# Attention scores contracted over half of the array, and row maxima taken over two banks at once

### What does this kernel compute?

```python
q = (x @ Wq + bq).reshape(B, S, H, Dh)
latent = x @ Wl + bl
k = (latent @ Wk + bk).reshape(B, S, H, Dh)
v = (latent @ Wv + bv).reshape(B, S, H, Dh)
scores = jnp.einsum('bihd,bjhd->bhij', q, k) * SCALE
attn = jax.nn.softmax(scores, axis=-1)
out = jnp.einsum('bhij,bjhd->bihd', attn, v).reshape(B, S, D)
```

### What does the change do?

All four groups get a stack of their own with 2 heads in each 64-row half, so that each score product contracts over 64 rows, those of the half in which its head lies. The order of the row tiles is such that most neighbouring score products lie in opposite halves. Two PSUM banks become one tile, and from unit 1 on one reduction of VectorE takes the maxima of two key halves over both banks. The stacks of groups 2 and 3 no longer lie in reused memory, so two copies on ScalarE go, and their loads come earlier; the loads of a group are cut in two halves, twice as many transfers of half the size. The run-ahead of the row tiles is 36 plus 2 in each of the first 5 bursts, where it was 37 plus 1 in each of the first 9.

```diff
+PH = GH // 2
 SPLIT_ROWS = 3 * DH
+STACK_LOADED = 16 * 3 * 2
...
-ROW_BANK, COL_BANK, OUT_BANK = (0, 1, 5, 7), (2, 3, 4), 6
+ROW_BANK, COL_BANK, OUT_BANK = (0, 1, 4, 5), (2, 3, 7), 6
 BURSTS = TT
 MAX_TILES = (TT // IB) * GH * IB
-AHEAD = MAX_TILES + 5
-CATCH_UP = 9
+AHEAD = MAX_TILES + 4
+CATCH_UP = 5
...
-FIRST_ROWS, FIRST_ROW_BANK = MAX_TILES // IB, (0, 1, 4, 5)
-
-LATE_BURST, LATE_COL_BANK = 53, (5, 7)
+FIRST_ROWS = MAX_TILES // IB
+
+LATE_BURST, LATE_COL_BANK = 53, (4, 5)
...
-        qs = sb("q_stack", [P, 2, GH, TOKENS], F16)
-        ks = sb("k_stack", [P, 2, GH, TOKENS], F16)
+        qs = sb("q_stack", [P, GROUPS, PH, TOKENS], F16)
+        ks = sb("k_stack", [P, GROUPS, PH, TOKENS], F16)
...
-        late_words = {2: xT_both[:].bitcast(F32).rearrange("p a c n -> p (a c n)"), 3: r2[:, 2048:4096]}
-        k_stack = [ks[:, 0], ks[:, 1]] + [late_words[g].bitcast(F16).rearrange("p (h n) -> p h n", h=GH)
-                                          for g in (2, 3)]
...
-        bank = [ctx.enter_context(nc.psum_tensor(f"bank{k}", [P, NB], F32)) for k in range(8)]
+        bank01 = ctx.enter_context(nc.psum_tensor("bank01", [P, 2, NB], F32))
+        bank2, bank3 = [ctx.enter_context(nc.psum_tensor(f"bank{k}", [P, NB], F32)) for k in (2, 3)]
+        bank45 = ctx.enter_context(nc.psum_tensor("bank45", [P, 2, NB], F32))
+        bank6, bank7 = [ctx.enter_context(nc.psum_tensor(f"bank{k}", [P, NB], F32)) for k in (6, 7)]
+        bank = [bank01[:, 0], bank01[:, 1], bank2, bank3, bank45[:, 0], bank45[:, 1], bank6, bank7]
+        row_banks = [bank01, bank45]
...
-            return flat.rearrange("p (a h d) -> p a d h", h=GH, d=DH)
+            return flat.rearrange("p (b h d) -> p b d h", h=PH, d=DH)
...
         def load_group(eng, g, which, loaded=None, tokens=slice(0, TOKENS)):
             sources = (qT_hi, qT_lo, qT_hi) if which == "q" else (kT_hi, kT_hi, kT_lo)
-            stack = qs[:, g % 2] if which == "q" else k_stack[g]
-            rows = slice(HALF * (g % 2), HALF * (g % 2 + 1))
-            for part in range(3):
-                at = HALF * (g // 2) + DH * part
-                eng.dma_start(stack[at:at + DH, :, tokens], sources[part][rows, g // 2, tokens])\
-                   .then_inc(loaded or (q_loaded if which == "q" else k_loaded)[g], 16)
+            stack = (qs if which == "q" else ks)[:, g]
+            for half in range(2):
+                rows = slice(HALF * (g % 2) + BLOCK * half, HALF * (g % 2) + BLOCK * (half + 1))
+                for part in range(3):
+                    at = HALF * half + DH * part
+                    eng.dma_start(stack[at:at + DH, :, tokens], sources[part][rows, g // 2, tokens])\
+                       .then_inc(loaded or (q_loaded if which == "q" else k_loaded)[g], 16)
...
-            at = HALF * (g // 2) + SPLIT_ROWS
-            eng.dma_start(qs[at:at + 2 * GH, g % 2, :, ib * NB:(ib + 1) * NB],
-                          mT[:].unsqueeze(1).to_broadcast([2 * GH, GH, NB])).then_inc(m_loaded, 16)
+            for half in range(2):
+                at = HALF * half + SPLIT_ROWS
+                eng.dma_start(qs[at:at + GH, g, :, ib * NB:(ib + 1) * NB],
+                              mT[GH * half:GH * (half + 1), :].unsqueeze(1).to_broadcast([GH, PH, NB]))\
+                   .then_inc(m_loaded, 16)
...
-                return u, r // HT, r % HT, jb
-            return u, r // TT, (r // IB) % HT, r % IB
+                return u, (0, 2, 1, 3)[r % GH], r // GH, jb
+            p, jb = divmod(r, IB)
+            return u, (2, 0, 3, 1)[p % GH], p // GH, jb
+
+        def half_rows(hh):
+            return slice(HALF * (hh // PH), HALF * (hh // PH + 1))
...
-            for g in (2, 1, 3):
-                load_group(sp, g, "q")
+            load_group(sp, 1, "q")
             sp.wait_ge(k1_lo_done, 4)
             load_group(sp, 1, "k")
-            sp.wait_ge(late_slots_ready, 2)
+            for g in (2, 3):
+                load_group(sp, g, "q")
+                load_group(sp, g, "k")
             for u in range(1, UNITS):
                 sp.wait_ge(mT_done, u + 1)
                 load_maxima(sp, u)
-                if u == 1:
-                    load_group(sp, 2, "k")
-                    load_group(sp, 3, "k")
...
-            act.wait_ge(q1_full, 4)
-            for g in (2, 3):
-                act.activation(late_words[g].rearrange("p (h n) -> p h n", h=GH),
-                               max_rows[:, 1, :].unsqueeze(2).to_broadcast([P, GH, NB]), ACT.Copy)\
-                    .then_inc(late_slots_ready, 1)
...
-                elif n < FIRST_ROWS:
+                else:
                     pe.wait_ge(*((q1_lo_done, 2) if n < 2 else (v1_done, 2)))
-                rows = slice(0, HALF) if n < AHEAD else slice(0, P)
-                pe.matmul(bank[row_bank_of(n)][:], qs[rows, g % 2, hh, it * P:(it + 1) * P],
-                          k_stack[g][rows, hh, jb * NB:(jb + 1) * NB],
+                rows = half_rows(hh)
+                pe.matmul(bank[row_bank_of(n)][:], qs[rows, g, hh % PH, it * P:(it + 1) * P],
+                          ks[rows, g, hh % PH, jb * NB:(jb + 1) * NB],
                           start=True, stop=True).then_inc(rows_full, 1)
...
-                pe.matmul(col_bank((exp_done, tile + 1))[:], k_stack[g][:, hh, jt * P:(jt + 1) * P],
-                          qs[:, g % 2, hh, ib * NB:(ib + 1) * NB],
+                rows = half_rows(hh)
+                pe.matmul(col_bank((exp_done, tile + 1))[:], ks[rows, g, hh % PH, jt * P:(jt + 1) * P],
+                          qs[rows, g, hh % PH, ib * NB:(ib + 1) * NB],
                           start=True, stop=True).then_inc(cols_full, 1)
...
-                    row_tile(row)
-                    row += 1
+                    for _ in range(2):
+                        row_tile(row)
+                        row += 1
...
+            def row_pair_max_of(n):
+                u, hh, it, jb = row_of(n)
+                dve.wait_ge(rows_full, n + 2)
+                if n % MAX_TILES == 0 and u >= 2:
+                    dve.wait_ge(m16_done, u - 1)
+                dve.tensor_reduce(row_max[:, u % 2, it, hh, :], row_banks[n // IB % 2][:], AX_X, ALU.max)\
+                   .then_inc(rows_max_done, IB)
...
-                row_max_of(n)
+                if u == 0:
+                    row_max_of(n)
+                elif n % IB == 0:
+                    row_pair_max_of(n)
...
-            dve.wait_ge(exp_done, (UNITS - IB) * BURSTS * GH)
```

More of the change, by code:

```diff
@@ L183, in build @@
         mT = sb("mT", [2 * GH, NB], F16)
-        max_rows = sb("max_rows", [P, 2, GH])
+        max_rows = sb("max_rows", [P, PH])
         rt = sb("route", [P, 12, TT, EXPERTS])
@@ L253, in build @@
         q_cleared = signal("q_cleared")
-        late_slots_ready = signal("late_slots_ready")
         k_max_rows_set = signal("k_max_rows_set")
@@ L397, in heads_inmost @@
             flat = w if len(w.shape) == 2 else w.rearrange("p c n -> p (c n)")
-            return flat.rearrange("p (a h d) -> p a d h", h=GH, d=DH)
+            return flat.rearrange("p (b h d) -> p b d h", h=PH, d=DH)
         def in_groups(w):
             flat = w[:] if len(w.shape) == 2 else w[:].rearrange("p c n -> p (c n)")
-            return flat.rearrange("p (a d h) -> p a d h", h=GH, d=DH)
+            return flat.rearrange("p (b d h) -> p b d h", h=PH, d=DH)
         small_signals = split_signals("small")
@@ L460, in build @@
         for dst, vec in ((bq, a["L1_attn_bq"]), (bk, a["L1_attn_bk"])):
-            for g in range(GROUPS):
-                vector_loads.append((dst[HALF * (g % 2):HALF * (g % 2 + 1), g // 2:g // 2 + 1],
-                                     vec.rearrange("(g h d) -> g d h", g=GROUPS, h=GH)[g]))
+            for pair in range(HEADS // PH):
+                rows = slice(BLOCK * (pair % GH), BLOCK * (pair % GH + 1))
+                vector_loads.append((dst[rows, pair // GH:pair // GH + 1],
+                                     vec.rearrange("(s h d) -> s d h", h=PH, d=DH)[pair]))
         for s in range(2):
@@ L480, in row_bank_of @@
         def row_bank_of(n):
-            return (FIRST_ROW_BANK if n < FIRST_ROWS else ROW_BANK)[n % len(ROW_BANK)]
+            return ROW_BANK[n % len(ROW_BANK)]
         def load_group(eng, g, which, loaded=None, tokens=slice(0, TOKENS)):
             sources = (qT_hi, qT_lo, qT_hi) if which == "q" else (kT_hi, kT_hi, kT_lo)
-            stack = qs[:, g % 2] if which == "q" else k_stack[g]
-            rows = slice(HALF * (g % 2), HALF * (g % 2 + 1))
-            for part in range(3):
-                at = HALF * (g // 2) + DH * part
-                eng.dma_start(stack[at:at + DH, :, tokens], sources[part][rows, g // 2, tokens])\
-                   .then_inc(loaded or (q_loaded if which == "q" else k_loaded)[g], 16)
+            stack = (qs if which == "q" else ks)[:, g]
[5 more added lines that the diff above has]
```

(50 more changed lines are left out.)

### Where does the old version spend its time?

One profiled execution on the slowest core, in us unless ns is written; L12 is line 12 of the kernel. 1 busy time (PEld: TensorE's weight loads), 2 busy tenths in 40 slices (PEclk: granted clock), 3 DMA queues, 4 the chain that ended last, 5 costly groups with the idle time before them and its releaser, 6 DMA issues.

```text
span 519.7 us, 6930 instructions; the slowest of 8 cores (510.6 to 519.7 us)
## 1 busy us (share of the span) xinstructions
PE 468.0 (90%) x2588; PEld 224.3 (43%) x2588; DVE 361.7 (70%) x699; ACT 270.9 (52%) x472; POOL 145.2 (28%) x151
## 2 busy tenths in 40 slices
PE   0599887998559988999999999999997999999997
PEld 0348734656334312333333332322443645666556
DVE  4954589536786898999999999992356684444335
ACT  3551563276243416778778787879743532222330
POOL 3696169181514000010202021010003332222330
PEclk9988877788556757999999999999998999999999
DMA  7945200000000270050000001000000000000002
GB/s 215 283 76 137 66 1 1 1 0 10 32 0 32 60 92 3 7 80 23 1 23 2 25 0 24 23 1 5 0 1 0 1 1 1 1 1 2 0 1 81
DMA packets 22243, 17.05 MB, mean 33 GB/s; under 512 B 8129, under 2 KB 20802, under 8 KB 22210
## 3 DMA queue, kind: packets, MB, share of 16 engines
q1 hardware_dynamic: 22170, 16.59, 13.6%
q10 hardware_dynamic: 40, 0.03, 0.0%
HBM read 12.16 MB, written 1.05 MB: 25 GB/s over the span
## 4 chain that ended last, share of the span: by engine, by line
PE 74%; DVE 14%; POOL 4%; ACT 3%; issue 2%; DMA 2%; SPq 0%; DVEq 0%; ACTq 0%
PE bank L1045 31%; PE bank L1294 12%; PE bank L1282 11%; PE bank L1221 10%; PE bank L1149 4%; DVE row_max L1646 3%; POOL r L726 2%; DVE r L1438 2%; DVE r L1559 2%; PE bank L1059 1%; POOL rstd L718 1%; DVE bn L1419 1%; DMA x_tok<-in_L_attn_x_dram 1%; PE bank L1304 1%; ACT r L987 1%
## 5 line engine op out<-in xcount | busy, mean ns | idle before, releaser
L1646 DVE TENSOR_REDUCE row_max<-bank 128x1 f32<-128x512 f32 x256 | 156.9, 680 | 8.3 <-PE bank L1221 8.3
L987 ACT ACTIVATE r<-bank 128x512 f32<-128x512 f32 x256 | 131.4, 598 | 30.7 <-PE bank L1282 30.7
L1294 PE MATMUL bank<-r 128*32 128x512 f32 x512 | 68.2, 605 | 0.9 <-ACT r L987 0.8
L803 POOL TENSOR_TENSOR r<-r 128x512 f16<-128x512 f32 x32 | 37.5, 1176 | 78.0 <-ACT r L1007 78.0
L1000 ACT ACTIVATE r<-bank 128x512 f32<-128x512 f32 x32 | 19.0, 597 | 76.0 <-PE bank L1045 76.0
L1718 DVE TENSOR_TENSOR r<-r,bank 128x512 f32<-128x512 f32 x32 | 21.8, 685 | 45.2 <-PE bank L1045 44.0
L1221 PE MATMUL bank<-k_stack,q_stack 128*128 128x512 f16 (+1 forms) x128 | 51.3, 434 | 1.4 <-DVE row_max L1646 1.3
L1282 PE MATMUL bank<-q_stack,k_stack 128*128 128x512 f16 x128 | 50.0, 391 | 1.9 <-DMA q_stack<-mT 1.9
L1045 PE MATMUL bank<-xT,wg_hi 128*128 128x512 f16 x128 | 43.9, 384 | 1.0 <-DVE xT L1458 0.7
L1045 PE MATMUL bank<-xT,wu_hi 128*128 128x512 f16 x128 | 43.3, 379 | 0.0
L1045 PE MATMUL bank<-wd_hi,r 128*128 128x256 f16 x256 | 42.3, 273 | 0.0
(11 more groups left out here) (231 smaller groups left out, 844.1 us busy)
## 6 DMA issues: line engine op xcount, KB each, us to landing
k_stack<-in_L_ffn_Wg_dram SPq DMA_DIRECT2D x1, 2048.0 KB, 12.3
q_stack<-in_L_ffn_Wu_dram SPq DMA_DIRECT2D x1, 2048.0 KB, 12.8
q_stack<-r SPq DMA_DIRECT2D x9, 128.0 KB, 4.7
x_tok<-in_L_attn_x_dram SPq DMA_DIRECT2D x4, 256.0 KB, 4.8
wd_hi<-in_L_attn_w_dram SPq DMA_DIRECT2D x1, 1024.0 KB, 10.6
wd_lo<-in_L_attn_w_dram SPq DMA_DIRECT2D x1, 1024.0 KB, 13.2
r<-in_L_ffn_Wd_dram SPq DMA_DIRECT2D x4, 256.0 KB, 2.7
route<-in_L_ffn_Wd_dram SPq DMA_DIRECT2D x4, 256.0 KB, 2.7
```

Of the source, the lines that this page charges most:

```text
L803: pool.tensor_tensor(h_moe[1][:, of % 2, m, at], silu[:, j % 4, :], h_moe[0][:, of % 2, m, at], ALU.subtract).then_inc(hmoe_lo_done, 1)
L987: act.activation(probs[:, tile % P_SLOTS, :], col_bank((exp_done, tile + 1))[:], ACT.Exp, scale=SCALE).then_inc(exp_done, 1)
L1294: last = pe.matmul(bank[OUT_BANK][32 * hh:32 * hh + 32, :], v_aug[:, jt, GH * g + hh, :], probs[:, (n * GH + hh) % P_SLOTS, :], start=(jt ...
L1646: dve.tensor_reduce(row_max[:, u % 2, it, hh, jb:jb + 1], bank[row_bank_of(n)][:], AX_X, ALU.max)\
```

### How long did it take before?

| | |
|---|---|
| time, median of 3 runs | 517.26 us |
| lowest and highest | 517.23 and 520.83 us |
| span of the profiled execution (slowest core) | 519.7 us |
| spans of the cores in that execution | 510.6 to 519.7 us |
| PE busy | 468.0 us (90%) |
| VectorE busy | 361.7 us (70%) |
| ScalarE busy | 270.9 us (52%) |
| GpSimd busy | 145.2 us (28%) |

### What was predicted before the run?

TensorE bounds the kernel where the change acts, then VectorE would: 52 bursts x 0.30 = 15.6 us gained, less about 3 us, leaves 12.5 us off about 517, so 505 us, 8 times in 10 between 495 and 517.

### What happened to the run time?

The edit cost 1.9% of the run time.

The kernel became slower. Its time is 528.52 us, the median of 5 executions, against 517.26 before. The ratio of the mean times is 1.0191 with a 95% interval of 1.0151 to 1.0232; it leaves out one execution of 558.28 us, in which the cores of one die had a lower granted clock. The slowest core of the profiled execution took 526.8 us, with TensorE 451.4 us busy (86%) and VectorE 362.0 us (69%).

What follows compares the result with a forecast made beforehand.

Steps and rivals of the forecast that it cites:

- a burst of 2.53 us: Steady bursts with row tiles: a burst falls from 2.83 us to about 2.53 us, bound by VectorE.
- the gain of 15.6 us: Some 52 bursts with row tiles: each gets 0.30 us shorter, 15.6 us in all.
- the loss of 3 us: Transfers ahead of the first row tiles, two transfers of maxima and bank pairs not ready: about 3 us lost.
- 1.15 us estimated: VectorE's row maxima: one maximum over 1,024 elements takes 1.15 us in place of 1.24 us.
- The step on TensorE: Score products of a burst: opposite halves run side by side, so eight take the time of four, 0.88 us.
- The 1.95 us that the prediction had for TensorE: TensorE's time for a burst if opposite halves run side by side: 1.95 us, where it was 2.83 us.
- ScalarE's 2.06 us: ScalarE's four exponentials in a burst: 2.06 us, under VectorE's burst of about 2.53 us.
- The rival: TensorE's clock: half of 52 bursts at half clock, 3.9 us each, about 537 us; chance of slower by any way 0.13.

### Why was the prediction wrong?

It said 505 us, 495 to 517, by three steps: TensorE's eight score products of a burst shrink to the time of four, VectorE then sets a burst of 2.53 us and 52 bursts gain 15.6 us, and some 3 us go the other way. The kernel took 528.5 us, 11 us more than before. Two terms failed, the gain of 15.6 us and the loss of 3 us, and one was missing. (A burst has four column tiles for ScalarE, four row tiles for VectorE and eight value products; eight bursts are a unit, and the steady ones are bursts 9 to 48.)

**The loss was mis-sized, and it is the main cause of the outcome.** The change cuts the loads of the query and key stacks and of the biases into twice as many transfers, and the queue takes some 0.62 us for each, half or whole. Twelve transfers instead of six stand ahead of the first row tile, and TensorE stood still for 2.9 to 3.7 us before it on the eight cores, where it had been 0 to 1.7; eight more bias loads push the load of the FFN's weights behind them back by about 5 us (from 41 to 46 us, medians of the traces); the maxima go in two transfers. The first column tile came at 198.2 us instead of 190.5. Of these 7.7 us, 2.0 lie between VectorE's first low part of the keys and the first row tile and 2.2 between that and the first column tile, and these two parts recurred in every run with the doubled transfers, at 2.0 to 2.7 us and 1.6 to 2.7. The 2.8 us ahead of them did not recur so steadily, 0.2 to 3.9 us, so at most part of them can be put down to the bias loads, and what made the rest stays open. With the number of transfers put back alone, the ratio to the kernel before went from 1.0191 to 0.9988, some 10 us; with one reduction for each tile in both kernels it went from 1.0079 to 0.9938, some 7 us. The prediction had set aside 3 us for this and for pairs of banks that aren't ready. It had counted the transfers and not the time that the queue takes to issue them, nor the bias loads. The Trainium skill, "DMA: Bandwidth & Descriptors", section "Rules for kernel authors", says of two transfers to disjoint partition halves: "Don't bother — they serialize". Its reason is that both halves go over the same DMA engines. This trace agrees in the outcome, seen at the queue that issues them: the groups of three took 1.91 and 1.82 us to issue and the groups of six 3.83 and 4.15.

**The gain of 15.6 us did not come, because VectorE's pace was taken from its busy time.** The size of one reduction over two banks was right: 1.15 us estimated, 1.14 measured from one start to the next. The working had slips beside it: its terms add up to 2.50 us and not 2.53, and a reduction of one bank takes 0.60 us from start to start and not 0.62, as the 3.10 us of five hold the end of the last one. Neither is what failed. What failed is the overlap of VectorE with TensorE: a pair of banks comes free only when both tiles in it are read, and there are two pairs. While TensorE is in the value products, about 1 us, it can't refill them, so VectorE waits (19.3 us in all on the slowest core), and when VectorE has just begun on a pair, TensorE waits (0.21 and 0.71 us in two neighbouring steady bursts). The eight bursts of a unit took 22.63 us, 2.83 us each, where they had taken 22.83 us before: 0.2 us gained in place of the 2.4 forecast. With one reduction for each tile VectorE did more work, 19.46 of 20 us busy, and a unit took 21.93 us; the time ratio fell from 1.0191 to 1.0079, some 6 us. So the second half of the change, one instruction over two banks, cost time by itself: it saved 0.06 us of VectorE's work a pair and took away the hand-over of single banks.

**The start of the bursts had no term in the sum.** The first nine bursts, in which the row tiles catch up, took 37.2 us after the first column tile instead of 33.3. Most of that too is the pairs: 34.6 us with single reductions, on cores whose clock came up as late, and 33.1 with reductions of half the size, but 38.6 with the catching up spread over ten bursts. About 1 us is the clock, as said below.

**The step on TensorE was right in direction and wrong in size.** Opposite halves do run side by side: two column tiles took 0.40 us where one takes 0.39, and with all products over 128 rows a unit took 23.18 us instead of 22.63. The Trainium skill, "TensorE: Matmul & The Clock Gate", section "Part 3: Packing small matmuls — row/col tiling", has products in different row groups run concurrently, their starts some 4 ns apart; the trace agrees that they do, with starts 13 ns apart. But the products of a burst don't fall into four such pairs. The text ahead of the prediction has most neighbouring score products lie in opposite halves, and from the sixth burst on that is not so: with a run-ahead of 36 and ten extra row tiles, the program's order in a burst is four products of the lower half and then four of the upper, so that one of its seven neighbouring pairs lies in opposite halves. In a steady burst the records show one column tile of each half start together (301.698 and 301.711 us); the lower half's other three follow 0.22 us apart, and then come the rest of the upper half's, which wait for VectorE and ScalarE. What the other order would give, no run shows. The 1.95 us that the prediction had for TensorE was not reached in any run either. A burst has four column tiles and three banks for them, so the fourth has to wait for the first one's exponential: with reductions of half the size a burst still took 2.7 us, and the fourth column tile began 1.07 us after the first; with the exponentials halved too it took 2.5 us. The sum had ScalarE's 2.06 us as a throughput and left out that its first result stands in TensorE's way.

**The rival was seen and did not decide.** The prediction's way to a slower kernel was the clock, at 28 us for half of the bursts. At the start of the bursts the granted clock did stay at the lower level, 1.2 GHz, until 9.8 us or more after the first column tile, where before it was 2.8 to 5.0. What that costs is seen where the cores of one run differ. With single reductions the first nine bursts took 33.7 us where the clock rose after 3.8 to 4.3 us, and 34.6 where it rose after 9.0 to 9.9; with reductions of half the size it was 31.0 to 31.3 us against 33.1. In the changed kernel they took 37.1 to 37.3 us on seven cores and 39.4 on the slowest core, whose clock rose only after 16.5 us. So the late clock cost 1 to 2 us, and 2 more on the slowest core. With all products over 128 rows the clock was back at 2.4 GHz 2.8 to 5.6 us after the first column tile, and the first nine bursts took 37.5 us all the same; there the halves don't overlap either. In the steady stretch it was 1.00 throughout.

**What is left of the change.** The contraction over halves by itself, with the transfers of before and single reductions, gave a ratio of 0.9938 (0.9905 to 0.9970), about 3 us faster. In the traces its steady unit was 21.93 us instead of 22.83, 4.3 us over the 39 steady bursts; 1.3 us of that went at the start of the bursts (34.6 against 33.3), most of it on the cores whose clock rose late (33.7 us where it rose after 3.1 to 4.0 us, 34.6 to 35.1 after 9.0 to 11.7). That kernel's stacks hold their rows in another order and its scores are not the reference's; whether a layout with the right scores can be loaded with as few transfers, no run shows. The three parts taken one by one, some 3 us gained, 6 lost to the pairs and 7 to 10 to the transfers, add up to 10 to 13 us, where 11 were measured.

### What carries over to other kernels?

Count the transfers ahead of the first use of a tensor, and price each at the queue's time to issue one, here 0.62 us: cutting a layout in halves doubles them whatever the bytes. When an engine takes turns with another over a few banks, its busy time is no floor; a wider instruction that holds two banks can cost more than the fixed time that it saves, so see first how many free banks the producer has left while the consumer works. Before you credit a faster producer, look for the next ring that it runs into, here three banks for four tiles. And write out the order of the program in the stretch that counts: an order of tiles that alternates halves in the first burst did not in the steady ones.

### What did the runs show of the hardware?

In the program a row tile stands behind each column tile. In the records of the kernel after, in 41 of the bursts on each core, the second product to start is another column tile, ahead of row tiles that stand before it in the program. It starts 13 or 14 ns after the first in 35 of them (301.698 and 301.711 us on core 4) and 132 to 139 ns after it in the other six. Read with the order of the heads, it is the third column tile, the first one of the other half. In the kernel before and with all products over 128 rows the records keep the program's order. The two halves thus seem to take their products in order each for itself; that is read from the order of the records alone. No run shows whether a count of finished products still tells which one is finished.

The Trainium skill, "TensorE: Matmul & The Clock Gate", section "Part 3: Packing small matmuls — row/col tiling", has matmuls start and end strictly in program order; these records differ from that in the order of the starts, and the measurement decides here.
